# An expert's steps moved among the slots of layer 1's loop, and two of ScalarE's three operations exchanged

### What does this kernel compute?

```python
scores = softmax(xt @ gate_w.T); top_vals, idx = top_k(scores, 2)
xs = xt[:, None, :] * weights[:, :, None]
for e in range(8):
    h  = silu(xs @ w1[e].T + b1[e])          # 128 -> 128
    x2 = h @ w2[e].T + b2[e]
    x3 = xs @ w3[e].T + b3[e]
    y  = y + sum(x2 * x3 * (idx == e), axis=1)
z = silu(xt @ sw1.T) * (xt @ sw2.T) @ sw3.T
x = x + attention(xn) * silu(y + z)
```

### Which lines change?

The third, fourth and fifth slot of each expert change: VectorE's first step stands two slots behind the first product where it stood four, the last product six where it stood five, and VectorE's second step six where it stood seven. On ScalarE half the sigmoid is computed ahead of the gate rows; its waits move with it.

```diff
-EXPERT_AT = {e: (a, a + 1, a + 4, a + 5, a + 7) for e, a in enumerate((0, 6, 11, 17, 22, 28, 33, 39))}
+EXPERT_AT = {e: (a, a + 1, a + 2, a + 6, a + 6) for e, a in enumerate((0, 6, 11, 17, 22, 28, 33, 39))}
@@ expert_act
                     A(TH[:, :], bank(B_H), ACT.Tanh, scale=0.5, bias=hb1[:, e:e + 1]).then_inc(th1_r, 1)
+                    act.wait_ge(th1_r, due(th1_r, b, 3 + e))
+                    if e:
+                        act.wait_ge(he_r, due(he_r, b, e))
+                    A(AA[:, :], TH[:, :], ACT.Identity, scale=0.5, bias=halfc).then_inc(sig1_r, 1)
                     if e >= 2:
                         act.wait_ge(y_c, due(y_c, b, e - 1))
                     elif e == 0:
                         act.wait_ge(fo1_ps, due(fo1_ps, b, 1))
                     A(C3[e % 2], bank(B_U), ACT.Identity, bias=w("b3", e, 1)).then_inc(c3_r, 1)
-                    act.wait_ge(th1_r, due(th1_r, b, 3 + e))
-                    if e:
-                        act.wait_ge(he_r, due(he_r, b, e))
-                    A(AA[:, :], TH[:, :], ACT.Identity, scale=0.5, bias=halfc).then_inc(sig1_r, 1)
```

### What did one profiled run look like?

One profiled execution on the slowest core, in us unless ns is written; L12 is line 12 of the kernel. 1 busy time (PEld: TensorE's weight loads), 2 busy tenths in 40 slices (PEclk: granted clock), 3 DMA queues, 4 the chain that ended last, 5 costly groups with the idle time before them and its releaser, 6 DMA issues.

```text
span 1184.0 us, 27731 instructions
## 1 busy us (share of the span) xinstructions
PE 870.9 (74%) x11832; PEld 553.8 (47%) x11832; DVE 738.5 (62%) x1373; ACT 578.5 (49%) x942; POOL 427.7 (36%) x259
## 2 busy tenths in 40 slices
PE   3978986497787898568677798658778678554676
PEld 1566763253345675225335676325333567322233
DVE  6867685766545686666653868566652677563651
ACT  3225772632363776442254677263235477360254
POOL 5105563034321756022531466204341086501430
PEclk8988997799998999778998999779999887676899
DMA  7901110194023111069004121009502311009000
GB/s 273 251 2 38 56 39 19 56 318 151 2 56 82 48 57 38 1 198 309 20 2 108 47 66 39 19 12 316 188 2 56 82 66 57 20 16 310 33 2 9
DMA packets 52411, 102.60 MB, mean 87 GB/s; under 512 B 6216, under 2 KB 40152, under 8 KB 48424
## 3 DMA queue, kind: packets, MB, share of 16 engines
q1 hardware_dynamic: 52288, 100.83, 28.4%
HBM read 70.95 MB, written 29.87 MB: 85 GB/s over the span
## 4 chain that ended last, share of the span: by engine, by line
PE 43%; DVE 26%; ACT 11%; issue 9%; DMA 5%; POOL 4%; SPq 1%; DVEq 0%; ACTq 0%; POOLq 0%
DVE R L1511 4%; PE PS L665 4%; PE PS L645 4%; PE PS L650 4%; POOL RG L532 4%; PE PS L732 3%; PE PS L894 3%; PE PS L827 3%; PE PS L812 3%; DVE M L1663 3%; ACT RG L1252 2%; PE PS L725 2%; DMA QR<-d_e 2%; DVE FB L1351 2%; DVE FB L1348 2%
## 5 line engine op out<-in xcount | busy, mean ns | idle before, releaser
L532 POOL TENSOR_TENSOR RG<-RG,MB 128x1024 f32<-128x1024 f32 x96 | 227.8, 2402 | 166.4 <-DMA MB<-d_m 139.1
L1511 DVE TRANSPOSE_TENSOR_REDUCE R<-RG 128x32 f32<-128x1024 f32 x128 | 158.2, 1240 | 91.6 <-ACT RG L1149 89.6
L1149 ACT ACTIVATE RG<-PS 128x512 f32<-128x512 f32 x256 | 145.9, 601 | 107.7 <-PE PS L732 82.9
L1663 DVE TENSOR_REDUCE M<-PS 128x1 f32<-128x512 f32 (+3 forms) x176 | 108.5, 638 | 110.7 <-PE PS L847 110.3
L1107 ACT ACTIVATE RG<-RG 128x1024 f32<-128x1024 f32 x128 | 134.5, 1061 | 22.0 <-POOL RG L532 21.7
L725 PE MATMUL PS<-QBD,KS 128*128 128x64 bf16 x2048 | 104.0, 201 | 13.9 <-DMA QR<-d_e 11.9
L767 PE MATMUL PS<-RG,VP 128*32 128x64 f32 x4096 | 89.7, 233 | 31.0 <-ACT RG L1107 30.8
L1252 ACT ACTIVATE RG<-PS 128x384 f32<-128x384 f32 (+1 forms) x192 | 89.5, 543 | 45.5 <-PE PS L880 44.9
L725 PEld LDWEIGHTS PS<-QBD,KS 128*128 128x128 bf16 x2048 | 89.6, 103 | 38.4 <-issue 29.8
L732 PE MATMUL PS<-QR,ET 128*128 128x32 bf16 x2560 | 105.1, 194 | 0.0
L1195 ACT ACTIVATE TH<-PS,hb 128x512 f32<-128x512 f32 x32 | 22.0, 687 | 164.6 <-PE PS L817 164.6
(11 more groups left out here) (246 smaller groups left out, 1581.9 us busy)
## 6 DMA issues: line engine op xcount, KB each, us to landing
MB<-d_m SPq DMA_DIRECT2D x32, 512.0 KB, 3.7
MB<-d_w SPq DMA_DIRECT2D x16, 512.0 KB, 4.5
RG<-d_w SPq DMA_DIRECT2D x16, 512.0 KB, 12.3
d_c<-RG SPq DMA_DIRECT2D x28, 256.0 KB, 4.6
KS<-d_k SPq DMA_DIRECT2D x16, 384.0 KB, 5.8
QR<-d_e SPq DMA_DIRECT2D x8, 768.0 KB, 8.4
KS<-d_c SPq DMA_DIRECT2D x8, 768.0 KB, 8.6
QR<-d_c SPq DMA_DIRECT2D x8, 768.0 KB, 9.5
```

The source lines that it names most:

```text
L532: nc.gpsimd.tensor_tensor(tile, tile, MB[:, u % 2, :], ALU.subtract).then_inc(sub_pool, 1)
L1149: A(tile[:, :, g * NQ:(g + 1) * NQ], bank(B_S + n % NSB).rearrange("p (h q) -> p h q", h=H), ACT.Copy).then_inc(sc_copied, 1)
L1511: V.tensor_reduce(R1[:, kb, :], tile.rearrange("p (a c) -> p a c", c=32), AX.X, ALU.max, apply_transpose=True).then_inc(red_done, 1)
L1663: V.tensor_reduce(M1[:, :].rearrange("p (h t) -> p h t", t=T)[:, h0:h0 + heads, tile], bank(bank1(i), heads * width).rearrange("p (a k) -> ...
```

### How long did it take before?

| what | us |
| --- | --- |
| median of three runs | 1181.0 |
| profiled execution, its own time | 1185.78 |
| its span | 1184.0 |
| TensorE (PE) busy | 870.9 (74%) |
| VectorE (DVE) busy | 738.5 (62%) |
| ScalarE (ACT) busy | 578.5 (49%) |
| GpSimd (POOL) busy | 427.7 (36%) |
| the maxima of layer 1 (line 1663), 176 of them, busy | 108.5 |
| idle time of VectorE before them | 110.7 |
| an expert's last product (line 827), 64 matmuls, busy | 40.4 |
| idle time of TensorE before them | 39.2 |

### Did it help?

Run time went down by 0.59%.

The changed kernel takes 1177.62 us against 1181.0 us, the medians of 19 executions each. The ratio, which leaves out the two slowest executions of the changed kernel (1183.84 and 1184.77 us), is 0.9941, with a 95% interval from 0.9912 to 0.9969. That is a gain of 7.0 us (0.0059 times 1181.0), where the medians alone differ by 3.4 and 18 were forecast. The profiled execution has a span of 1175.8 us.

What follows compares the result with a forecast made beforehand. TensorE and VectorE waiting for each other in the first part of layer 1's loop were taken as the bound; 4.5 us a batch, 18 in four, off 1181.0 gives 1163 us, range 1150 to 1177.

Steps and rivals of the forecast that it cites:

- the last product of an expert would no longer wait for VectorE's first step: Layer 1's loop, first part: nearly all of TensorE's 39.2 us in 20 waits at this product should go.
- the size of the loop's first part: Layer 1's loop, 276 to 311 us: falls from 35 to about 30.5 us, 4.5 us a batch, 18 in four.
- the waits for free score banks: TensorE in the loop's first part: 10.1 us in sum before, named among what comes to limit the part.
- nothing change behind it: From 311 us on: ScalarE's exponentials and TensorE, 29.04 us busy of 37.00, set the pace; no gain expected.
- wait for the sigmoid no more at its new place: VectorE's moved first step: ScalarE's exchange brings the sigmoid forward, so VectorE should not wait for it; no separate size.
- The way to the other side: VectorE idles about 0.4 us behind 32 products; TensorE's 39.2 us return as bank waits, plus 13: 1194 us; slower 0.06.

### Why the prediction fell short

The prediction said that the kernel would be faster, 1163 us, and it is faster, by 7.0 us instead of 18. All of it is about layer 1's loop, where TensorE forms one score bank in each slot up to slot 43, VectorE takes the bank's maxima, and the steps of the eight experts stand in between. Leads are counted from the first expert's tanh of either kernel. Point by point:

- That the last product of an expert would no longer wait for VectorE's first step was right: 39.2 us of waits became 5.6 us.
- **The step that failed is the size of the loop's first part.** The prediction let the part up to 311 us of the kernel before, where score bank 32 begins, fall from 35 to 30.5 us, 4.5 us in each batch, with the waits for free score banks as one of its limits, and nothing change behind it. The changed kernel is 4.9 us ahead at bank 21, but 2.8 us at bank 32 in the first batch, and 2.8, 2.9, 2.9 and 1.0 us in the four, 9.5 us together and not 18. Behind that, where the prediction expected nothing, the lead of the first batch falls to 1.2 us at slot 44. The term that was mis-sized is the waits for free banks: they were 10.1 us and grew to 33.9. With them and the next expert's first product, which now waits 6.1 us, only 3.7 us are left of the 33.6 us that went at the last product.
- **The main cause is that from score bank 22 on two PSUM banks take turns instead of four.** TensorE then has to wait for the maxima of the bank before last, and a VectorE that trails has no room to trail in. All 24 waits for a free bank lie at bank 22 or behind it. In the first batch the wait at bank 22 is 2.19 us where it was 1.00, and at bank 33 it is 1.52 us where there was none: 2.7 of the 3.7 us by which the lead falls between bank 21 and slot 44. The changed kernel with four banks up to score bank 31 took 1157.11 us, ratio 0.9762 to the kernel before, 21 us less than the change alone, and the lead at slot 44 was 5.7 us in the first batch; the waits for banks were 13.3 us.
- That is not a gain of the banks: the kernel before with the same four banks had a ratio of 1.0006, with the bank waits that it lost added to the wait for VectorE's step (49.6 us). Each of the two limits hides the other. With both moved the gain is 28 us, with the places and the sigmoid 7, with the banks none.
- That the lead at bank 21 comes near the 4.5 us is in part luck, as the prediction did not reckon with TensorE's clock. In the kernel before, the granted clock fell at the first expert's last product. From its start to bank 8 the first batch took 4.90 us at a granted clock of 0.65, and the fourth 3.23 us at 1.00, so about 1.7 of the 4.9 us are the clock's. In the changed kernel it falls at slot 23 instead (0.53 from 294.7 to 298.1 us), where the lead goes from 3.7 us at bank 22 to 2.8 at bank 24.
- The prediction took VectorE to wait for the sigmoid no more at its new place. It waits there 29 times, 17.3 us in all, 0.45 to 0.70 us each; with ScalarE's old order, the gate rows in front of the sigmoid, it waits 30.1 us, and the new places then gain nothing (ratio 1.0046). The exchange on ScalarE alone does nothing either (1.003). So the two halves of the change pay only together.
- The way to the other side that the prediction named, that VectorE would wait for the product in its own slot, hold its maxima back, and make TensorE wait for banks, had the right form and the wrong cause. Waits for banks are what took most of the gain, but behind slot 21 alone and not in all slots. VectorE's wait for the product does not make them: with that step one slot later it falls from 20.1 to 7.2 us, the waits for banks stay at 33.9 us, and the ratio is 0.995 as against 0.9941.

What was not settled: with the old places for experts 4 to 7 and the new ones for the others, the lead at slot 44 is 2.4 us and not 3.7. Of these 1.3 us 0.9 go between banks 22 and 24, where the clock falls in that kernel too: the fourth expert's last product took 2.02 us. TensorE's wait of 2.19 us at bank 22, just ahead of it, is the same in both; that the wait brings the fall is not shown. Behind slot 44 the changed kernel gains 1.1 us again in the first batch, where the granted clock up to the last exponentials is 1.00 in place of 0.91. In the second batch it is 1.00 in both kernels, and the lead there goes from 1.2 to 0.9 us. So this late gain comes with the clock; whether the change moved the clock there or it only fell so, no run separates.

On turning banks the Trainium skill says, in "Perfetto Trace Analysis", section "Matmuls", that independent matmul groups should rotate through different PSUM banks so that the reading of one overlaps the next group's matmuls. The runs agree, with a condition: the longer rotation is worth 21 us beside this change and nothing without it.

### What carries over to other kernels?

When a step is moved so that one engine can run further ahead of another, look up how many buffers lie between the two over the whole stretch, not only where the wait is today: a lead that four buffers carry is taken back where two begin. Two limits that stand in series, here a late step and a short rotation, each look worth little or nothing when removed alone; try them together before either is dropped. And where an engine's program is moved earlier, its next operand can become the last to arrive, as the sigmoid did here, so the order on the engine that makes it belongs to the same change.

### What did the runs show of the hardware?

TensorE's clock at half rate in one place can cost nearly half of what the moves under study gain: 1.7 us, where the changed kernel is 3.7 us ahead at bank 22. In the kernel with VectorE's second step one slot later, the second and the third batch come to slot 22 alike, with the same wait of 2.19 us, and then differ in the clock alone. The last product of the fourth expert, in the second batch and then in the third:

```profile
569.71 0.22 PE L845 MATMUL PS<-KS,QR 128*128 128x128 bf16 x1 [2.19 <-DVE M L1663]
...
572.10 2.02 PE L827 MATMUL PS<-HH,WC 128*128 128x512 f32 x2
...
849.27 0.22 PE L845 MATMUL PS<-KS,QR 128*128 128x128 bf16 x1 [2.19 <-DVE M L1663]
...
851.07 1.08 PE L827 MATMUL PS<-HH,WC 128*128 128x512 f32 x2
```

The stretches around them, with the granted clock as the third number from the end:

```profile
571.00:574.40 3.40, 3.40 (x12) 1.97 (x11) 0.74 (x2) 0.00 (x0) 0.32 (x1) 0.52 0.00 0
850.70:854.10 3.40, 3.08 (x22) 1.75 (x20) 1.42 (x3) 1.02 (x2) 1.13 (x2) 1.00 0.00 0
```

At a granted clock of 0.52, nearly all of it at 1.2 GHz, the pair of matmuls takes 2.02 us in place of 1.08, and score bank 24 comes 1.7 us later, 24.85 us behind the tanh against 23.17. By slot 44 the third batch has lost this again (61.59 us behind the tanh against 61.07), as its clock falls later: it is 0.86 from slot 25 to slot 44, where the second batch has 0.95. In the changed kernel the same stretch in the first batch has a granted clock of 0.53; in the kernel before the same product took 1.13 us. What TensorE did before the clock fell was to wait 2.19 us for a bank; but in the third batch it waited as long, and the clock stayed at 2.4 GHz. The Trainium skill's page "TensorE: Matmul & The Clock Gate", section "HAM oscillation — how this bites in real kernels", describes a clock that falls after gaps in the engine's work, so that the next work starts slow. The second batch agrees in that the clock fell behind a gap; the third shows that a gap of this length does not always bring it.
